# A vision layer with eight experts: splitting the expert stage's work anew between VectorE, ScalarE and GpSimd

### What is the reference?

```python
logits = xf @ router_w
gate_vals, idx = jax.lax.top_k(logits, K)          # K = 2 of E = 8
gates = jax.nn.softmax(gate_vals, axis=-1)
out = jnp.zeros_like(xf)
for e in range(E):
    h = jax.nn.relu(xf @ w1[e] + b1[e]) @ w2[e] + b2[e]   # 128 -> 512 -> 128
    y = _layernorm(xf + h, gamma[e], beta[e])
    w = jnp.sum(jnp.where(idx == e, gates, 0.0), axis=-1)
    out = out + w[:, None] * y
...
h = h + _L0_attn_ref(_layernorm(h, axis=-1), ...)
h = h + _L0_ffn_ref(_layernorm(h, axis=-1), ...)
```

### What does the change do?

- **Bias as a weight row.** The input X3 of the experts is centred, so its 128 features sum to zero. The first row of each expert's first weight is subtracted from all rows (`first_row_off`; `head` holds that row broadcast to 128 partitions), feature 0 of the split input is set to 1, and the freed row 0 of the split weights takes b1 by a small DMA (`bias_rows`).
- **Relu as the high part.** With no bias to add, ScalarE writes relu from PSUM straight into the high part, and VectorE takes each low part as max(PSUM, 0) minus the high part, all four blocks of an expert. `rel` and its cast go; the PSUM bank is held until the low part is done.
- **GpSimd one expert ahead.** VectorE, between its steps of the attention stage, does the subtractions for the first four first weights and the first two second weights. GpSimd does the other weights in the expert stage, one expert ahead, and adds up; VectorE weighs (`weigh`: times factor and gamma in one operation for each tile). TensorE reads the split weights where they are; the copies to slots go and all loops are written out.
- **Row means on ScalarE** for all eight second weights. ScalarE also makes eps + mean of squares beside its root. Weights are loaded in pairs.
- **Router products first**, ahead of the first expert's products. The filler matmuls about the second normalization are regrouped. The beta products go into the last expert's window, and the sum with them stands before the last expert's `close_sum`.

The core of the diff (semaphore declarations, removed helpers and unchanged lines left out):

```diff
+            def pair_first(e):
+                nc.sync.dma_start(raw[:, 0, e:e + 2, :], w1[e:e + 2].rearrange("e p f -> p e f")).then_inc(s_w1[e // 2], 16)
+            def pair_second(e):
+                nc.sync.dma_start(raw[:, 1, e:e + 2, :].rearrange("p e (f d) -> p e f d", d=D),
+                                  w2[e:e + 2].rearrange("e (f p) d -> p e f d", p=128)).then_inc(s_w2[e // 2], 16)
+            def pair_head(e):
+                nc.sync.dma_start(head[:, e % 4:e % 4 + 2, :], w1[e:e + 2, 0, :].partition_broadcast(128)).then_inc(s_head[e // 2], 16)
+            def bias_rows(lo, hi):
+                sp.wait_ge(w1_high, hi)
+                sp.wait_ge(w1_low, hi)
+                for k in range(2):
+                    nc.sync.dma_start(parts[0:1, lo:hi, k, :].bitcast(F32), b1_row[lo:hi, k, :].bitcast(F32)).then_inc(s_row[lo], 16)
...
+            pair_first(0)
+            pair_head(0)
+            pair_second(0)
+            pair_first(2)
+            pair_head(2)
             nc.sync.dma_start(rw[:, :], router_w).then_inc(s_rw, 16)
+            pair_second(2)
+            pair_second(4)
...
+            pair_first(4)
+            pair_first(6)
+            sp.wait_ge(w1_sub, 4)
+            pair_head(4)
+            pair_head(6)
+            sp.wait_ge(b1_high, 1)
+            sp.wait_ge(b1_low, 1)
+            bias_rows(0, 4)
+            for e in range(4, E):
+                bias_rows(e, e + 1)
...
+            pool.wait_ge(b1_high, 1)
+            nc.gpsimd.tensor_tensor(b1_row[:, 1, :], b1_raw[:, :], b1_row[:, 0, :].bitcast(F32), ALU.subtract).then_inc(b1_low, 1)
...
+            def first_row_off(e):
+                pool.wait_ge(s_w1[e // 2], 16)
+                pool.wait_ge(s_head[e // 2], 16)
+                nc.gpsimd.tensor_tensor(raw[:, 0, e, :], raw[:, 0, e, :], head[:, e % 4, :], ALU.subtract).then_inc(w1_sub, 1)
+            def low_first(e):
+                pool.wait_ge(w1_high, e + 1)
+                nc.gpsimd.tensor_tensor(parts[:, e, 1, :], raw[:, 0, e, :], parts[:, e, 0, :].bitcast(F32),
+                                        ALU.subtract).then_inc(w1_low, 1)
+            remainder(0)
+            remainder(1)
+            pool.wait_ge(x3_low, 2)
+            pool.wait_ge(w1_sub, 4)
+            pool.wait_ge(w1_low, 4)
+            pool.wait_ge(w2_low, 2)
+            centre_second(2)
+            first_row_off(4)
+            pool.wait_ge(acc_ok, 2)
+            for e in range(2, E):
+                low_second(e)
+                if e < 6:
+                    low_first(e + 2)
+                if e + 1 < E:
+                    centre_second(e + 1)
+                if e < 5:
+                    first_row_off(e + 3)
+                add(e - 2)
             add(E - 2)
-            pool.wait_ge(acc_ok, E)
-            pool.wait_ge(z_last, 1)
-            nc.gpsimd.tensor_tensor(acc[:, 0, :], acc[:, 0, :], z[:, 0, :], ALU.add).then_inc(out_pool, 1)
...
+            def first(e, f, begin=False):
+                q = e * FT + f
+                if q >= 2:
+                    pe.wait_ge(lo_ok, q - 1)
+                if f == 0:
+                    pe.wait_ge(s_row[e], 32)
+                w = [parts[:, e, k, 128 * f:128 * f + 128] for k in (0, 1)]
+                for i, j in ((0, 0), (1, 0), (0, 1)):
+                    for n in range(2):
+                        if begin and i == 0:
+                            pe.wait_ge(x3_low if j else x3_high, n + 1)
+                        mm = nc.tensor.matmul(PS[:, 2 * (f % 2) + n, 0:TOK // 2], w[i], X3p[:, j, HALVES[n]],
+                                              start=(i + j == 0), stop=(j == 1))
+                mm.then_inc(g_ps, 1)
+            def second(e, f):
+                q = e * FT + f
+                w = [parts[:, e, k, 128 * f:128 * f + 128] for k in (2, 3)]
+                if f == 0:
+                    pe.wait_ge(w2_high, e + 1)
+                    pe.wait_ge(w2_low, e + 1)
+                pe.wait_ge(hi_ok, q + 1)
+                for i, j in ((0, 0), (1, 0), (0, 1)):
+                    if j:
+                        pe.wait_ge(lo_ok, q + 1)
+                    for n in range(2):
+                        if f == 0 and e and i + j == 0:
+                            pe.wait_ge(ysum_ok, 2 * e - 1 + n)
+                        mm = nc.tensor.matmul(PS[:, 4 + n, 0:TOK // 2], w[i], hs[:, j, f, HALVES[n]],
+                                              start=(f + i + j == 0), stop=(f == FT - 1 and j == 1))
+                mm.then_inc(mm2_done, 1)
+            def turn_back(e, bank=6):
+                pe.wait_ge(ysum_ok, 2 * e + 2)
+                if e and bank == 6:
+                    pe.wait_ge(zg_ok, e)
                 for t in range(TILES):
                     mm = nc.tensor.transpose(tile5(bank, t), ysum[:, 128 * t:128 * t + 128], ident)
                 mm.then_inc(turn_ps, 1)
...
             pe.wait_ge(bc_ps, 3)
+            pe.wait_ge(s_rw, 16)
+            for t in range(TILES):
+                if t in (0, 2):
+                    pe.wait_ge(x3_ok, 1 + t // 2)
+                mm = nc.tensor.matmul(PS[:, 5, E * t:E * t + E], X3[:, 128 * t:128 * t + 128], rw[:, :], start=True, stop=True)
+            mm.then_inc(lg_ps, 1)
             first(0, 0, begin=True)
             first(0, 1)
-            pe.wait_ge(x3_ok, 2)
-            pe.wait_ge(s_rw, 16)
-            for t in range(TILES):
-                mm = nc.tensor.matmul(PS[:, 5, E * t:E * t + E], X3[:, 128 * t:128 * t + 128], rw[:, :], start=True, stop=True)
-            mm.then_inc(lg_ps, 1)
-            pe.wait_ge(relu_ok, 1)
             first(0, 2)
             pe.wait_ge(lg_sb, 1)
...
+            pe.wait_ge(acc_ok, 2)
+            for e in range(E):
+                first(e, 3)
+                if e + 1 < E:
+                    first(e + 1, 0)
+                else:
+                    pe.wait_ge(gate_ok, 1)
+                    pe.wait_ge(lo_ok, E * FT - 1)
+                    for t in range(TILES):
+                        mm = nc.tensor.transpose(tile5(0, t, E), W8[:, t, :], ident)
+                    mm.then_inc(wT_ps, 1)
+                second(e, 0)
+                if e:
+                    turn_back(e - 1)
+                for f in range(1, FT):
+                    if e + 1 < E and f < 3:
+                        first(e + 1, f)
+                    if e + 1 == E and f == 2:
+                        pe.wait_ge(s_gb, 32)
+                        pe.wait_ge(wT_sb, 1)
+                        for t in range(TILES):
+                            mm = nc.tensor.matmul(tile5(0, t), wT[:, 128 * t:128 * t + 128], fb[:, :], start=True, stop=True)
+                        mm.then_inc(beta_ps, 1)
+                    second(e, f)
+            pe.wait_ge(lo_ok, E * FT)
+            turn_back(E - 1, 2)
+            turn_back(E - 1, 6)
...
             def means(e):
-                act.wait_ge(s_w2[e], 16)
+                act.wait_ge(s_w2[e // 2], 16)
+                act.wait_ge(w2m_ok, e)
                 for f in range(FT):
-                    m = nc.scalar.activation(junk[:, f, :], raw[:, 1, e % (E // 2), 128 * f:128 * f + 128], ACT.Identity,
+                    m = nc.scalar.activation(spare[:, f, :], raw[:, 1, e, 128 * f:128 * f + 128], ACT.Identity,
                                              scale=1.0 / D, accum_out=w2m[:, e, f:f + 1])
...
-                nc.scalar.copy(X3p[:, 0, HALVES[half]], X3[:, HALVES[half]]).then_inc(x3_high, 1)
+                nc.scalar.activation(X3p[:, 0, HALVES[half]], X3[:, HALVES[half]], ACT.Identity,
+                                     scale=cst[:, C_REST:C_REST + 1], bias=cst[:, C_ONE:C_ONE + 1]).then_inc(x3_high, 1)
...
+            nc.scalar.copy(acc[0:TOK - 512, 4, :], PS[0:TOK - 512, 7, 0:D]).then_inc(acc_ok, 1)
+            means(7)
+            def high(e, f):
+                q = e * FT + f
+                act.wait_ge(g_ps, q + 1)
+                if e:
+                    act.wait_ge(mm2_done, q - FT + 1)
+                nc.scalar.activation(in_halves(hs[:, 0, f, :]), halves(2 * (f % 2)), ACT.Relu).then_inc(hi_ok, 1)
+            def sums(e, tiles, bank=6):
+                for t in tiles:
                     nc.scalar.activation(junk[:, t, :], tile5(bank, t), ACT.Square,
                                          accum_out=ssq[:, t:t + 1]).then_inc(ssq_ok, 1)
+            def roots(e):
                 act.wait_ge(ssq_ok, e * TILES + TILES)
                 nc.scalar.activation(f_s[:, 0, :], ssq[:, :], ACT.Sqrt, scale=1.0 / D,
                                      bias=cst[:, C_EPS + 2:C_EPS + 3]).then_inc(froot, 1)
-            def scale(e):
-                act.wait_ge(ffac, e + 1)
-                act.wait_ge(zg_ok, e + 1)
-                for t in range(TILES):
-                    zt = nc.scalar.activation(z[:, t, :], tile5(6, t), ACT.Copy, scale=frw[:, t:t + 1])
-                zt.then_inc(z_ok, 1)
-            def window(pair, slot, begin=False, end=False):
```

(235 more changed lines are left out.)

259 lines of the change are left out of this document (53 added, 206 removed).

### What did one profiled run look like?

The page is one execution under the profiler, slowest core; times in us unless marked ns, Lnnn a source line. Parts: engine busy times, 40 slices in busy tenths (PEclk is TensorE's granted clock), DMA queues, the critical chain, the costliest instruction groups (busy, mean ns, idle before and its releaser), DMA issues.

```text
span 169.6 us, 3232 instructions
## 1 busy us (share of the span) xinstructions
PE 138.1 (81%) x1028; PEld 124.3 (73%) x1028; DVE 129.7 (77%) x281; ACT 89.1 (53%) x263; POOL 89.8 (53%) x81
## 2 busy tenths in 40 slices
PE   5999989983699669997999999868696986854950
PEld 5996757782589658985999899867685976743840
DVE  4247955879569995577478869999999999999454
ACT  1442524786701455567345997376674737445340
POOL 8934203199934433846513237767474767657331
PEclk9999999999659965699569999999999999999555
DMA  5999559329980000000003336050333311000002
GB/s 147 257 275 255 131 170 343 113 94 321 331 247 0 4 0 4 2 0 0 4 0 124 126 124 243 11 231 17 124 124 124 124 46 77 0 0 0 0 0 72
DMA packets 11273, 18.07 MB, mean 107 GB/s; under 512 B 2343, under 2 KB 7358, under 8 KB 11070
## 3 DMA queue, kind: packets, MB, share of 16 engines
q1 hardware_dynamic: 10514, 17.46, 31.7%
q10 hardware_dynamic: 396, 0.36, 0.9%
q0 software_dynamic: 352, 0.12, 0.4%
HBM read 9.22 MB, written 0.30 MB: 56 GB/s over the span
## 4 chain that ended last, share of the span: by engine, by line
DVE 37%; PE 32%; issue 12%; ACT 9%; DMA 5%; DVEq 2%; SPq 1%; POOL 1%; ACTq 0%; POOLq 0%
PE PS L677 9%; DVE hs L1249 8%; PE PS L477 7%; PE PS L529 6%; DMA wsh<-in_L_tok_conv_w_dram 5%; DVE f_s L1300 5%; DVE f_s L1298 4%; DVE ysum L1288 3%; DVE diag L1062 2%; PE PS L557 2%; PE PS L749 1%; PE PS L691 1%; PE PS L547 1%; ACT XT L775 1%; DVE X3p L1241 1%
## 5 line engine op out<-in xcount | busy, mean ns | idle before, releaser
L677 PE MATMUL PS<-hs,slot_w 128*128 128x296 f32 x192 | 33.0, 310 | 13.2 <-DVE ysum L1288 7.5
L677 PEld LDWEIGHTS PS<-hs,slot_w 128*128 128x128 f32 x192 | 28.1, 192 | 15.9 <-issue 7.5
L436 POOL TENSOR_TENSOR hs<-rel,hs 128x592 fp32r<-128x592 f32 x15 | 21.8, 1456 | 32.0 <-DVE hs L1249 32.0
L677 PE MATMUL PS<-X3p,slot_w 128*128 128x296 f32 x192 | 33.2, 318 | 1.8 <-DVE X3p L1241 0.8
L677 PEld LDWEIGHTS PS<-X3p,slot_w 128*128 128x128 f32 x192 | 29.3, 203 | 2.7 <-DVE X3p L1241 1.3
L928 ACT ACTIVATE rel<-PS,b1s 128x592 f32<-128x592 f32 x32 | 23.7, 763 | 9.6 <-PE PS L677 9.1
L477 PE MATMUL PS<-cst 128*128 128x128 f32 x188 | 28.4, 313 | 0.0
L477 PEld LDWEIGHTS PS<-cst 128*128 128x128 f32 x188 | 26.4, 224 | 0.5 <-DVE A L1203 0.2
L1249 DVE CAST hs<-rel 128x592 fp32r<-128x592 f32 x32 | 20.3, 634 | 3.1 <-ACT rel L928 2.2
L1252 DVE TENSOR_TENSOR hs<-rel,hs 128x592 fp32r<-128x592 f32 x17 | 20.6, 1214 | 0.6
L945 ACT ACTIVATE z<-PS,frw 128x128 f32<-128x128 f32 x35 | 9.8, 372 | 14.8 <-DVE frw L1306 14.8
(11 more groups left out here) (184 smaller groups left out, 238.5 us busy)
## 6 DMA issues: line engine op xcount, KB each, us to landing
slot_w<-parts SPq DMA_DIRECT2D x16, 512.0 KB, 3.0
raw<-in_L_ffn_w_dram SPq DMA_DIRECT2D x8, 256.0 KB, 4.1
xin<-in_x_dram SPq DMA_DIRECT2D x2, 864.0 KB, 9.1
wsh<-in_L_tok_conv_w_dram SPq DMA_DIRECT2D x6, 192.0 KB, 10.3
raw<-in_L_ffn_w_dram SPq DMA_DIRECT2D x1, 1024.0 KB, 9.1
wsh<-in_L_tok_conv_w_dram SPq DMA_DIRECT2D x4, 168.0 KB, 10.1
gbc<-in_L_ffn_gamma_dram SPq DMA_DIRECT2D x1, 512.0 KB
out_dram<-acc SPq DMA_DIRECT2D x2, 128.0 KB, 1.9
```

The source lines that it names most:

```text
L436: nc.gpsimd.tensor_tensor(hs[:, 1, f, :], rel[:, f, :], hs[:, 0, f, :].bitcast(F32), ALU.subtract).then_inc(lo_pool, 1)
L677: mm = nc.tensor.matmul(PS[:, bank + n, 0:TOK // 2], w[i], x[j][:, n * TOK // 2:(n + 1) * TOK // 2], start=start and k == 0, stop=stop and ...
```

### How fast was the old version?

| | before |
|---|---|
| median of 3 runs | 170.1 us (169.79 to 170.79) |
| the profiled execution's own time | 171.57 us, span 169.6 us |
| PE busy | 138.1 us (81%) |
| DVE busy | 129.7 us (77%) |
| ACT busy | 89.1 us (53%) |
| POOL busy | 89.8 us (53%) |
| chain that ended last | DVE 37%, PE 32%, issue 12%, ACT 9%, DMA 5% |
| experts in steady repetition, 105 to 153 us | DVE busy 7.6 to 7.9 us of each 8 us, PE 5.6 to 6.8 us |

### What did the forecast say?

The prediction took TensorE and the chain of buffers and factor together to set an 8.5 us expert period. It summed 170.1 - 8.4 (experts) - 5 (attention) - 1 (end) = 155.7 and predicted 155.5 us, range 149.5 to 162.

### Faster or slower?

Change in run time: +2.3%.

| | before | changed |
|---|---|---|
| median | 170.44 us (4 runs, 169.79 to 171.5) | 174.72 us (4 runs, 173.42 to 175.1) |
| ratio | | 1.023, 95% interval 1.015 to 1.031 |
| span of the profiled execution | 169.6 us | 172.7 us |
| from the start to X3 | 77.6 us | 66.7 us |
| from X3 to the end | 92.0 us | 106.0 us |

The kernel became 2.3% slower (the interval goes from 1.5% to 3.1%). Some executions of a kernel run a few per cent longer, and every ratio here compares only the fast ones, so it can differ from the quotient of the medians. The attention stage gave 10.9 us and the expert stage took 14.0 us.

What follows compares the result with a forecast made beforehand.

Steps and rivals of the forecast that it cites:

- 8.4 us in the experts' windows: Expert stage: period falls from 9.69 us to 8.5 us, 1.2 us less in each of seven periods.
- 5 us in the attention stage: Attention stage: 7 us of delay from GpSimd's splitting goes; less VectorE's new splits and unshrinking fillers, 5 us gained.
- 1 us at the end: Kernel end: beta products (2.43 us) move into the last window, beta's add precedes the last sum; 1 us gained.
- a period of 8.5 us per expert: Expert stage: TensorE (about 8 us) and the chain of buffers and factor together set the period at 8.5 us.
- The upper bound of 9.3 us for VectorE: VectorE per expert: 6.8 us of work, up to 9.3 us if GpSimd holds two tensor_tensors for 1.2 us each.
- the start of the expert stage: Low input part with the zeroed row: its longer chain costs no more than the router's earlier products save.
- 2 us off: Attention stage: 7 us of delay taken as 5 us gained, for VectorE's splits, mostly in waits, and fillers that will not shrink.
- The strongest counter-case: VectorE and GpSimd collide, banks are held longer, weight splits land on attention's chain: both gains go, 171.5 us; slower given 0.05.

Runs made afterwards that it cites:

- the two orders put right: Changed kernel with ScalarE's second-weight cast at the window's end, expert 0's low parts before the top-1 search and gates just before the first finish: 157.97 us.

### Why was the prediction wrong?

The prediction was 155.5 us, faster, from three gains: 8.4 us in the experts' windows, 5 us in the attention stage, 1 us at the end. Measured were 174.7 us against 170.4 us. The step that failed is the first: the period of an expert, forecast at 8.5 us from busy times, was 11.93 us, because of a wait that the prediction did not follow.

**The main cause: ScalarE stands still, in program order, before a cast that waits for GpSimd.** The prediction took a period of 8.5 us per expert, set by TensorE with its buffers and the factor (the small operations that scale the normalization), from the busy times of VectorE (6.8 to 9.3 us) and TensorE (8 us). The period was 11.93 us. The durations it assumed were right: the low parts took 0.77 us each (0.83 assumed), the five weighings 1.38 us (1.4 assumed). What it left out was the order of waits over three engines. GpSimd adds the weighed expert, takes two low parts and centres a weight, 5.09 us to the cast; ScalarE had its cast of that weight between its second and third relu of the window, waited 4.62 us, and with it waited the relu, the sums of squares, VectorE's factor and the next weighing, 6.84 us: 11.93 us for a round. With the cast alone moved to the end of ScalarE's window, the kernel took 161.3 us instead of 174.7 us, and the periods fell to between 9.9 and 8.46 us, the shorter ones where GpSimd had less to do. With 2.54 us of GpSimd's work taken out between add and centring instead, a period of 11.93 us fell to 9.45 us and one run took 166.4 us. The weight was wanted by TensorE only two experts later: nothing but the place in the queue made it urgent. The Trainium skill ("Perfetto Trace Analysis", section "Tensor Engine Instruction") says "ACT/DVE/GPSIMD are strict FIFO", that is, they run their instructions in order; this trace agrees: sums of squares whose input was ready at 102.50 us started at 107.31 us, behind a cast with which they had nothing to do.

**The base of the sum was too large as well.** The gain of 8.4 us was seven times 1.2 us, but the seven periods of the kernel before were not all 9.69 us: the first was 8.4 us and the last 8.5 us, 65.3 us in all. At 8.5 us each the gain would have been 5.8 us. And with the two orders put right the seven periods still took 64.2 us, a gain of 1.1 us: two of them were 9.87 and 9.86 us; by the traces (no run took this apart) because VectorE's 128x5 tensor_tensor was held until GpSimd's fifth operation of the round ended (1.28 and 0.66 us instead of 0.17 us), and GpSimd's next add waited for what follows it. The upper bound of 9.3 us for VectorE priced this delay as busy time (6.8 us and two delays of 1.2 us are 9.2 us, and 8.9 us when only the excess over 0.17 us counts); it acted as a link of a loop.

**A second cause: the first windows.** The prediction priced the start of the expert stage at nothing. From X3 to the second sum it took 32.7 us against 24.3 us before. VectorE searched for the top-1 (the best expert of each token) before the first low parts and computed the gates before the third low part of expert 1; since a PSUM bank is now held until its low part is done, TensorE waited too (2.44 and 3.51 us at these two places). Three gate operations took 1.17, 0.96 and 1.19 us beside GpSimd's splits, where each took 0.20 us undisturbed. With only this order changed the stretch from X3 to the second sum took 25.4 us and the kernel 168.2 us instead of 174.7 us, the period unchanged.

**The attention stage: mechanism right, size wrong.** It was given 5 us and gave 10.9 us. Undisturbed, the three diagonals took 0.68 us instead of 3.32 us, as assumed. The prediction took 2 us off for VectorE's new splits and the fillers. But the fillers got shorter: TensorE was granted full speed from 34 to 67 us, against 0.68 to 0.97 of it in the same stage before, and its mean filler took 0.28 us instead of 0.32 us. With 21.3 us of idle GpSimd work put back into this stage alone X3 came 10.1 us later: seventeen subtractions that nothing needed cost nearly as much as the whole gain. (GpSimd's own work in that stage before was of like size, 26 us from 34 to 78 us.) How much of it is VectorE's delays and how much the clock, and whether the new splits fell into waits, no run separates.

**The end: right.** The prediction took 1 us for it. The beta products left the end, which became 2.2 us shorter (10.7 to 8.5 us). The add of beta now waits for GpSimd's last add and holds up the last sum (VectorE waits 1.71 us for it), and that window became 1.4 us longer (8.5 to 9.9 us). Net 0.8 us.

**The strongest counter-case named the wrong mechanism.** It held that VectorE and GpSimd would collide as before, with banks held longer, at 171.5 us. In the repeated windows of the changed kernel VectorE was busy for 4 to 6 of each 10 us, and its factor took 0.17 to 0.19 us per operation: there was no collision to speak of, because GpSimd's work had moved into the time in which VectorE waited. Its 171.5 us is nearer to the measured 174.7 us than the forecast is, but by another reason, and its other half, the attention stage losing its gain, did not happen. With both orders put right the kernel took 158.0 us, 5% less than before (the interval is 3.5% to 6.7%). That is inside the range of the forecast, but not by its sum: of 13.4 us in the span 10.9 us came from the attention stage and 1.1 us from the experts' periods. The two places in two queues had cost 16.5 us.

### What carries over to other kernels?

Before summing busy times per window, follow each wait once round the engines: an instruction placed early in an in-order queue makes everything behind it wait for its producer, however late its result is needed. Put work ahead of time (casts for coming weights) at the end of a window, and put the producer's step that others wait for first in its own queue. Count as a link of such a loop also an operation that is held until another engine's ends: with both queues put right by the traces it still set 9.87 us, where the windows without it took 8.46 to 8.63 us. When an engine's side work is moved out of a stage with small operations on SBUF, price its disturbance by every operation on the chain that is longer than its undisturbed twin, and look at the granted clock too.

### What did the runs show of the hardware?

- A 128x592 scalar_tensor_tensor with one input from PSUM took 0.77 us also while GpSimd worked (in the run with the cast moved, 120.69 us, beside GpSimd's 1.30 us from 120.10 us), where a 128x5 tensor_tensor of two SBUF inputs took 1.20 us instead of 0.17 us. The Trainium skill ("SBUF — State Buffer", section "Who interferes with whom") says that a VectorE instruction with two SBUF inputs contends with a GpSimd instruction that reads SBUF, and that with at most one it does not, outside the two-port modes; these rows agree. The diagonals, 1.90 us for three instead of 0.68 us with GpSimd busy, have one SBUF tensor as input. The same section says that tensor_scalar can take the shared ports in the two-port modes; that would fit, and no run here separates the mode.
- 21.3 us of GpSimd work that nothing waited for, in the attention stage, made the span 9.9 us longer (182.6 us instead of 172.7 us, one run).
- With both orders put right a 128x5 tensor_tensor that started at 98.85 us, beside a GpSimd subtraction of 98.83 to 100.12 us, ended at 100.13 us; in the next round one that started at 109.34 us beside a subtraction of 108.69 to 109.98 us ended at 110.00 us. In both rounds it lasted as long as what was left of GpSimd's operation.
- TensorE's granted clock was 0.50 from 60 to 66 us after a wait of 6.3 us, and 1.00 from 34 to 67 us in the kernel that had no such wait.

The two lines of the first point, VectorE's and GpSimd's timeline of the run with the cast moved:

```profile
120.69 0.77 DVE L1241 SCALAR_TENSOR_TENSOR hs<-PS,hs 128x592 fp32r<-128x592 f32 x1 [2.07 <-ACT hs L902]
```

```profile
120.10 1.30 POOL L434 TENSOR_TENSOR parts<-raw,parts 128x512 fp32r<-128x512 f32 x1
```
